# Cross-attention and expert layer: a new order of the first head pair's preparation, and a shorter, re-cut end of the routing

**Profiler page.** How to read it: one execution, slowest core, us unless ns; L and a number is a source line. 1 busy time by engine, 2 the same in 40 slices (tenths; PEclk the granted TensorE clock), 3 DMA queues, 4 the chain that set the end, 5 groups by cost and what they waited for, 6 DMA issues and landing times. The chain is left out here.

```text
span 1237.4 us, 33107 instructions
## 1 busy us (share of the span) xinstructions
PE 1088.0 (88%) x13015; PEld 711.1 (57%) x13015; DVE 982.7 (79%) x1789; ACT 729.3 (59%) x1297; POOL 648.3 (52%) x458
## 2 busy tenths in 40 slices
PE   1457999999999999999999999999969946999996
PEld 1323566566556656656665665666648932666663
DVE  5866999899899999989989999999945763555553
ACT  2524666666666666666666666666645632555553
POOL 1043783685477478368547646834449553333332
PEclk9686999999999999999999999999988976999999
DMA  8033331532423333252242333317536422332330
GB/s 274 1 95 79 83 92 49 132 82 64 124 72 92 87 86 88 54 130 80 68 119 78 93 80 91 84 41 219 195 115 225 166 86 76 55 56 50 59 53 10
DMA packets 104446, 117.02 MB, mean 95 GB/s; under 512 B 47389, under 2 KB 86494, under 8 KB 103006
## 3 DMA queue, kind: packets, MB, share of 16 engines
q1 hardware_dynamic: 91406, 100.01, 29.0%
q0 software_dynamic: 7152, 8.43, 3.8%
q10 hardware_dynamic: 5728, 6.38, 1.7%
HBM read 39.46 MB, written 36.87 MB: 62 GB/s over the span
## 5 line engine op out<-in xcount | busy, mean ns | idle before, releaser
L822 ACT ACTIVATE prob<-sc,key_bias 128x512 f32<-128x512 f32 x640 | 404.9, 683 | 154.9 <-PE sc L676 150.5
L950 DVE TENSOR_REDUCE part_max<-mx 128x1 f32<-128x427 f32 x768 | 418.4, 591 | 49.0 <-PE mx L693 49.0
L1092 POOL TENSOR_TENSOR prob_lo<-prob 128x1024 bf16<-128x1024 f32 x128 | 242.2, 1892 | 225.1 <-ACT prob L822 225.1
L962 DVE TENSOR_TENSOR prob_lo<-prob 128x1024 bf16<-128x1024 f32 x192 | 273.8, 1426 | 10.3 <-ACT prob L822 6.6
L720 PE MATMUL pv<-VV,prob 128*128 128x65 bf16 x2560 | 269.4, 193 | 3.7 <-POOL prob_lo L1092 3.5
L722 PE MATMUL pv<-VV,prob_lo 128*128 128x65 bf16 x2560 | 270.5, 196 | 0.0
L721 PE MATMUL pv<-VV,prob 128*128 128x64 bf16 x2560 | 269.3, 193 | 0.0
L720 PEld LDWEIGHTS pv<-VV,prob 128*128 128x128 bf16 x2560 | 240.6, 99 | 39.2 <-POOL prob_lo L1092 7.3
L721 PEld LDWEIGHTS pv<-VV,prob 128*128 128x128 bf16 x2560 | 238.1, 98 | 26.8 <-issue 0.6
L693 PE MATMUL mx<-K,Q 128*128 128x427 bf16 x768 | 238.4, 352 | 15.7 <-DVE K L1048 7.6
L675 PE MATMUL sc<-Q,K 128*128 128x512 bf16 x640 | 245.3, 383 | 0.6 <-ACT prob L822 0.6
(11 more groups left out here) (211 smaller groups left out, 1470.1 us busy)
## 6 DMA issues: line engine op xcount, KB each, us to landing
expert_inputs<-zeros SPq DMA_DIRECT2D x129, 129.0 KB, 2.7
we<-in_w_exp SPq DMA_DIRECT2D x8, 1536.0 KB, 7.8
Q<-we SPq DMA_DIRECT2D x45, 256.0 KB, 3.8
attention_out<-o_out SPq DMA_DIRECT2D x64, 128.0 KB, 1.9
o_in<-attention_out SPq DMA_DIRECT2D x16, 512.0 KB, 4.0
q32s<-q SPq DMA_DIRECT2D x126, 64.0 KB, 2.0
K<-we SPq DMA_DIRECT2D x48, 160.0 KB, 4.0
VV<-next_v SPq DMA_DIRECT2D x16, 322.5 KB, 3.8
```

Source lines behind the costliest of these rows:

```text
L822: act.activation(prob[:, s % PRING, j, :], sc[n % 2][:], ACT.Exp, bias=key_bias[:, t:t + 1], scale=HD ** -0.5).then_inc(exp_done, 1)
L950: dve.tensor_reduce(part_max[:, b_ % 2, qt, h:h + 1], mx[:, pl.part_banks(qt, h)[0]:pl.part_banks(qt, h)[-1] + 1, 0:pl.width], mybir.AxisL ...
L962: dve.tensor_tensor(prob_lo[:, s % PRING, 0:g, :], prob[:, s % PRING, 0:g, :], hi_half(prob[:, s % PRING, 0:g, :])[:, :, 1::2], ALU.subtra ...
L1092: pool.tensor_tensor(prob_lo[:, s % PRING, 0:g, :], prob[:, s % PRING, 0:g, :], hi_half(prob[:, s % PRING, 0:g, :])[:, :, 1::2], ALU.subtr ...
```

**Timings so far.**

| what | value |
|---|---|
| median of 3 runs | 1241.28 us (1240.6 to 1242.82) |
| the profiled execution's own time | 1239.33 us |
| its span | 1237.4 us |
| mean granted TensorE clock | 0.956 |
| TensorE matmul busy | 1088.0 us, 88% of the span |
| VectorE busy | 982.7 us, 79% |
| ScalarE busy | 729.3 us, 59% |
| GpSimd busy | 648.3 us, 52% |

**Reference program.**

```python
x = x + xattn(layernorm(x), ctx, ctx, length)      # 2048 queries, up to 1601 keys, 16 heads of 64
x = x + ffn(layernorm(x))                          # 8 experts, 2 of them per row

# xattn: q, k, v from layer-normed rows, rotary turn of q and k
q = rope(q_in @ Wq + bq); k = rope(k_in @ Wk + bk); v = v_in @ Wv + bv
scores = where(valid, (q @ k.T) / 8, -inf)
out = (softmax(scores) @ v) @ Wo + bo

# ffn
probs = softmax(xf @ gate_w.T); weights, idx = top_k(probs, 2); weights /= sum(weights)
out_all = (silu(xf @ w1.T) * (xf @ w3.T)) @ w2.T   # of the two chosen experts only
result = sum(weights * chosen outputs)
```

**Patch.** In the first pair: the rows of ones are written first, not just ahead of the maxima; each `turn` is ahead of the `low` of the unit before it; unit 4's low half goes from GpSimd to VectorE; half of the swaps of units 6 and 7 go from SyncE's to ScalarE's queue, and the other half is issued ahead of the second q chunk; a small Exp and the high halves of units 6 and 7 stand ahead of the scores. In the routing: place, weights and tables take fewer VectorE instructions with fewer waits between them; two high scatters go behind the low ones; part of TensorE's place and count sums is issued ahead of the last batch's choice; SyncE reads the registers of one tile, not of six, ahead of the first fetch; TensorE's warm-up has 24 matmuls, not 9, and no longer waits for the low scatters.

```diff
 # ScalarE, first pair
-                    for m in range(4):
+                    for m in range(3):
                         first_evacuate(m)
                         first_swap(m)
                     first_high(0)
+                    first_evacuate(3)
+                    first_swap(3)
+                    first_high(1)
                     first_evacuate(4)
                     first_swap(4)
-                    first_high(1)
...
-                    first_evacuate(6)
-                    first_evacuate(7)
+                    for m in range(6, 8):
+                        first_evacuate(m)
+                        first_swap(m)
+                    act.activation(exp_ready[:], key_bias[:, 0:1], ACT.Exp)
                     max_row(0, 0)
+                    first_high(6)
+                    first_high(7)
                     for s in range(LAG):
                         slot(0, s, False)
-                        if s == 0:
-                            first_high(6)
-                            first_high(7)
 # VectorE, first pair
+                    for a in range(2):
+                        dve.memset(K2[a][HD:HD + 1, :], 1.0).then_inc(ones_made, 1)
                     for m in range(6):
                         first_cosines(m)
-                        if m >= 2:
-                            first_low_k(m - 2)
...
                         if 1 <= m < 5:
                             first_turn(m - 1)
-                    for a in range(2):
-                        dve.tensor_copy(next_v[:, a, :, 2 * HD], validc[:])
...
+                        if m >= 2:
+                            first_low(m - 2)
+                    first_turn(4)
+                    first_v_low(0)
+                    first_low(4)
+                    first_turn(5)
+                    for v in range(1, pl.v_units):
                         first_v_low(v)
                     first_cosines(6)
                     first_cosines(7)
-                    for a in range(2):
-                        dve.memset(K2[a][HD:HD + 1, :], 1.0).then_inc(ones_made, 1)
...
                     first_turn(6)
+                    for b_, qt, h in pl.parts_of(-2):
+                        part(0, b_, qt, h)
                     first_turn(7)
-                    for b_, qt, h in pl.parts_of(-2) + pl.parts_of(-1):
+                    for b_, qt, h in pl.parts_of(-1):
                         part(0, b_, qt, h)
 # GpSimd, first pair
-                    first_low_q(4)
                     first_low_q(5)
 # SyncE, first pair
-                    for c in range(2):
-                        first_load_q((c,), first_q_loaded[c])
+                    first_load_q((0,), first_q_loaded[0])
+                    first_swap(6, (0,))
+                    first_swap(7, (0,))
+                    first_load_q((1,), first_q_loaded[1])
                     load_v(0, 0)
-                    first_swap(6, (0, 1))
-                    first_swap(7, (0, 1))
 # SyncE, experts
-                sp.wait_ge(owner_made, 1)
+                sp.wait_ge(tables_made, 2)
                 sp.sem_inc(load_turn, 1)
-                first = [place_of(i) for i in range(TURN)]
+                first = place_of(0)
                 for c in range(CH):
                     sp.wait_ge(scattered_low[c], 16 * QT)
-                for i in range(TURN):
-                    fetch(i, *first[i])
+                fetch(0, *first)
+                for i in range(1, TURN):
+                    fetch(i, *place_of(i))
 # GpSimd, scatters
+                EARLY = QT + 2
                 for c in range(CH - 2):
                     scatter_low(c)
-                    scatter_high(c)
+                    set_high(c)
+                    scatter_high(range(c * QT, min((c + 1) * QT, EARLY)))
                 for c in range(CH - 2, CH):
                     scatter_low(c)
...
+                scatter_high(range(EARLY, 2 * QT), True)
                 for c in range(CH - 2, CH):
-                    scatter_high(c, True)
+                    set_high(c)
+                    scatter_high(range(c * QT, (c + 1) * QT), True)
 # VectorE, end of the routing
                 place(2)
-                weights(2)
+                shares(2)
+                weigh_low(2)
                 keep_logits(3)
                 choose(3)
+                shares(3)
+                weigh_high(2)
                 place(3)
-                weights(3)
-                owners()
+                weigh_low(3)
+                tables()
+                weigh_high(3)
 # TensorE, end of the routing
-                places(3)
                 pe.wait_ge(x1_made, ST)
-                for t in range(ST):
-                    ins = pe.matmul(counts, ones_b[:], chosen[:, t, :], start=t == 0, stop=t == ST - 1)
-                ins.then_inc(counted, 1)
+                count_tiles(range(0, 3 * QT))
+                pe.wait_ge(pc_read, 3)
+                places_from(3, range(3 * QT), True)
+                pe.wait_ge(chosen_made, 4)
+                places_within(3, False)
+                count_tiles(range(3 * QT, ST)).then_inc(counted, 1)
...
                 pe.wait_ge(owner_made, 1)
-                pe.wait_ge(scattered_low[CH - 1], 16 * QT)
-                warm_up(9)
+                warm_up(24)
                 first = pe.value_load(owner[0:1, 0:1], min_val=0, max_val=E - 1)
```

More of the change, by code:

```diff
@@ L476, in _ @@
                 dve.tensor_tensor(ropek[:, 0, :], ropek[:, 0, :], invalid[:], ALU.add)
-                for n in range(C_TURNS, len(turns)):
+                for n in range(C_TURNS, len(turns) - 2):
                     low(n)
@@ L481, in _ @@
                 dve.tensor_tensor(bo_b[:], bias_bank[:, 0:D], bo_b[:], ALU.add).then_inc(bias_made, 1)
+                low(len(turns) - 2)
                 dve.wait_ge(bias_made, 1)
                 dve.tensor_scalar(bias_rows[:], bo_b[:], 2.0 / P, None, ALU.mult).then_inc(bias_made, 1)
+                low(len(turns) - 1)
                 dve.wait_ge(bias_made, 2)
@@ L557, in attend @@
         rden = sb("rden", [P, 2, QT])
+        exp_ready = sb("exp_ready", [P, 1])
         o_out = sb("o_out", [P, 2, QT, HD])
@@ L1297, in experts @@
         g8 = [sb(f"g8_{i}", [P, QT, E]) for i in range(3)]
-        pick = [sb(f"pick{i}", [P, QT, E]) for i in range(2)]
+        picks = sb("picks", [P, 2, QT, E])
+        pick = [picks[:, k] for k in range(2)]
+        picked_slots = sb("picked_slots", [P, 2, QT, E])
         top = sb("top", [P, 4, QT])
-        ew = sb("ew", [P, 4, QT])
+        ew = sb("ew", [P, 2, 4, QT])
         chosen = sb("chosen", [P, ST, E], BF16)
-        count = sb("count", [P, E])
         filled = sb("filled", [P, E, ST])
@@ L1330, in project_and_mix @@
     rank8, x_slots, zeroed = (have[k] for k in ("rank8", "x_slots", "zeroed"))
-    g8, pick, top, ew, chosen, before_b, ones_b, region, count, filled, tiles, tri = (have[k] for k in (
-        "g8", "pick", "top", "ew", "chosen", "before_b", "ones_b", "region", "count", "filled", "tiles", "tri"))
+    g8, pick, picks, picked_slots, top, ew, chosen, before_b, ones_b, region, filled, tiles, tri = (have[k] for k in (
+        "g8", "pick", "picks", "picked_slots", "top", "ew", "chosen", "before_b", "ones_b", "region", "filled", "tiles", "tri"))
     slot_of, slot_f, slot, first_low, ew_part, high_weight, ended, skipped, owner_f, owner = (have[k] for k in (
         "slot_of", "slot_f", "slot", "first_low", "ew_part", "high_weight", "ended", "skipped", "owner_f", "owner"))
-    scatter_f, scatters, row_f, tile_row = (have[k] for k in ("scatter_f", "scatters", "row_f", "tile_row"))
+    scatters, row_f, tile_row, tables_made = (have[k] for k in ("scatters", "row_f", "tile_row", "tables_made"))
     high_weighted, high_weights_set, scattered_low, scattered_high, owner_made = (have[k] for k in (
@@ L1579, in scatter_high @@
                     pool.wait_ge(high_weights_set, c + 1)
-                    for t in range(c * QT, (c + 1) * QT):
+                def scatter_high(tiles_, paced=False):
+                    for t in tiles_:
                         if paced and t % 2 == 0:
@@ L1620, in _, with note, then @@
                 chain = [0]
-                def then(ins):
+                def note(ins):
                     chain[0] += 1
                     ins.then_inc(picked, 1)
+                def then(ins):
+                    note(ins)
                     dve.wait_ge(picked, chain[0])
@@ L1645, in choose, with shares @@
                         then(dve.tensor_reduce(top[:, 3, :], g8[1][:], AX_X, ALU.max))
-                        then(dve.tensor_tensor(pick[k][:], g8[1][:], wide(3), ALU.is_equal))
+                        then(dve.tensor_tensor(pick[k], g8[1][:], wide(3), ALU.is_equal))
                         if k == 0:
-                            then(dve.scalar_tensor_tensor(out=g8[2][:], in0=pick[0][:], scalar=-3e38, in1=left,
+                            then(dve.scalar_tensor_tensor(out=g8[2][:], in0=pick[0], scalar=-3e38, in1=left,
```

(81 more changed lines are left out.)

34 lines of the change are left out of this document (16 added, 18 removed).

**Predicted.** Chains of short steps in two gaps, where no engine is full, were taken to set the pace. First pair 8 us plus routing's end 11 made 19; 18 off 1241.3 gave 1223 us, 8 in 10 between 1216 and 1232.

**Outcome.** Faster: a run takes 1.7% less time than it did.

The changed kernel takes 1219.5 us (median of 4 runs, 1219.4 to 1220.19) against 1240.99 us; the ratio is 0.9825, with a 95% interval of 0.9808 to 0.9842, so about 21.7 us less. The profiled execution took 1219.4 us with a span of 1217.5 us. That span is 19.9 us shorter than the one of before, whose profiled execution (1239.33 us) was a little faster than all of its timed runs.

The account below looks back on a forecast made before the run.

Parts of the forecast that it names:

- first pair: Preparation of the first pair: earlier maxima, table load off the path, no late Q chunk wait; 8 to 9 us, taken as 8.
- both gaps: First pair and routing's end: no engine is full, a chain of short steps sets the pace; 8 and 11 us.
- the start of the experts: Routing's end: fewer register reads and earlier scatters let the first expert fetch leave about 9 us earlier.
- give-back: Expert stage: later high scatters and stores may give a little back, so 18 us are taken instead of 19.
- Writing the rows of ones early: First pair: ones written in idle time and turns not behind low halves start the first maxima 4 to 5 us earlier.
- The table load of 1.28 us: First pair: the table load of 1.28 us leaves the path of the first exponential.
- the third: First pair: high halves of units 6 and 7 come far earlier, so the 2.57 us wait for late Q chunks goes.
- SyncE's twelve register reads: Routing's end, ahead of the first fetch: two reads at about 1.3 us instead of twelve at 7.8, 6.5 us less.
- The shortening of the routing: Routing's end: shorter steps and two high scatters moved behind bring the low scatters some 2.5 us forward.
- The clock at the first tile: First expert matmuls, at half clock before: a warm-up of 24 up to their start gives back about 2 us.
- The way to the other side: Expert stage: six fetched tiles run out before high scatters and first stores finish; TensorE stalls at half clock; 1245 us.

**Why the prediction was right, and which of its terms missed.**

The prediction was 1223 us with 1216 to 1232; 1219.5 was measured. Direction and size were right, and so was the reading that both gaps pass gains on: with the new preparation of the first pair alone the kernel took 12.5 us less (ratio 0.9899), so about 9 us are left for the passage from routing to experts. But three of its terms missed. The first pair was forecast at 8 us and gave more, the start of the experts at 9 us and gave more, and the give-back of "a little" was far larger. These misses partly cancel, and that the sum came so close is luck.

**First pair, 8 us forecast, 12.5 measured (10.3 to 14.9).** Writing the rows of ones early, and no longer holding the turns (the sums that finish q and k) behind the low halves of the unit before, was priced at 4 to 5 us together. The first block's maxima ended 5.1 us earlier (89.82 against 94.93 us), as forecast; with the rows of ones alone moved the kernel took 2.6 us less (1.0 to 4.2). The table load of 1.28 us did leave the path: it now runs at 84.26 us in an idle stretch. Up to the first exponential, 7.1 us were won (95.29 against 102.36 us). The mis-sized term is the third, that the wait of 2.57 us for the late Q chunks goes, and no more. From the first exponential to the first finished block another 5.7 us were won, and the place of the two late high halves, from which these chunks are made, accounts for most of it. With only these two put back behind the first scores, the first exponential was as early as in the changed kernel, but the first block came 5.2 us later, the attention stage ended 4.6 us later, and the kernel took some 3.7 us more (give or take 3.1). The wait on TensorE was one of several that hang on the same chunks: ScalarE stood still for 5.50 us behind it, and TensorE ran at a granted clock of 0.63 from 90 to 120 us, against 0.78 with the high halves put back and 0.91 in the changed kernel. A wait was priced by its own length and not by what followed it. That the forecast took 8 instead of the 8 to 9 of its terms, for overlap, went the wrong way as well. Chance has a part in these traces: another profile with the first pair of the kernel before had a clock of 0.71 in that stretch, a wait of 4.03 us on ScalarE, and its first block 2.3 us earlier. And the ones and the high halves make up about half of the 12.5 us; the new order of turns and low halves, the swaps and the early table load were never run one by one.

**Start of the experts, 9 us forecast.** Counted from the end of the attention stage, the first fetch left 11.1 us earlier and the first expert matmul came 11.85 us earlier. SyncE's twelve register reads took 7.8 us between the last table (1023.8 us) and the first fetch (1031.6). With only one tile's two reads ahead of the fetch, it left 1.8 us behind the last table, and the kernel took 8.1 us less (5.9 to 10.2) by this alone. That step was right, about 6 us; the rest of the 8.1 fits the clock of the first tile. The shortening of the routing was forecast at 2.5 us, by the end of the low scatters; the last of them was issued 5.5 us earlier, counted from the end of the attention stage (114.0 instead of 119.5 us behind it). That is the second mis-sized term. By these two traces 2.1 us of it are the last choice, which stands further ahead in VectorE's order, and 1.6 are the fewer steps of place and weights. The remaining 1.8 are a wait: before, VectorE stood still for 3.08 us ahead of the last batch's place, released by something that the profile doesn't name; in the changed kernel the place follows 1.5 instead of 3.3 us behind the choice, with other work in between. Whether the change removed this wait is not shown: in a kernel with the same new routing and the high halves put back, VectorE stood still for 1.93 us there. The first fetch then left 4.7 us behind the last table: the landing of the low scatters held it, as forecast, 3.6 us behind the issue of the last one (3.1 to 3.4 in four other profiles where the reads did not hold it).

**The clock at the first tile, 2 us forecast.** The first 12 expert matmuls took 2.87 instead of 4.65 us, 1.8 us less, right in size. That it reached the end is not shown. With a warm-up of 9 in the changed kernel these matmuls took 5.21 us, and the second tile started 3.5 us later, yet the profiled span was no longer (1216.8 against 1217.5 us); the times can't tell (1.7 us more, give or take 2.7). Nor are 24 matmuls needed where the work follows at once: with one tile's registers read ahead in the kernel before, a warm-up of 9 ended a microsecond ahead of the tile, and the 12 matmuls took 2.89 us. The Trainium skill, page "TensorE: Matmul & The Clock Gate", section "Wait — 56ns, not 53.3ns?", has 426.7 ns from start to start of 512-column matmuls at 1.2 GHz and 215.7 ns at 2.4 GHz. The trace agrees on the first: the weight loads of the warm-up stand 0.43 us apart up to 1009.97 us.

**The give-back, 1 us forecast, 5.4 us by the profiles.** The way to the other side was said to be that six fetched tiles are used up before the high scatters and the first stores are done, so that TensorE stalls; its price, an end at 1245 us, came without a sum. It happened, mildly. The last high scatter is issued at 1027.6 us and the first store leaves at 1031.48, 18.3 us behind the first expert matmul, and not 12.3 as before. The seventh tile's fetch waits for that store, and TensorE loses 1.9 us. From then on 37 of 39 stores wait for the one ahead of them, 4.66 us apart on average, so that the last leaves 4.4 us behind its rows instead of 0.8. TensorE ended its work 23.4 us earlier than before, the kernel 19.9. All eight profiles fit this. In the five where the first store leaves 11.9 to 13.2 us behind the first expert matmul, the last store leaves 0.8 us behind its rows; in the three where it leaves 18.3 to 19.6 us behind (the changed kernel, the one with the high halves put back, the one with a warm-up of 9), the last store waits for the one ahead and leaves 2.3 to 4.4 us late. How many stores wait on the way tells nothing (22 and 23 of 39 in the latter two, and 34 in a kernel whose last store was on time). With the high scatters of the changed kernel not paced, the last store was released by its rows again and the stage took 2 to 4 us less from its first matmul on, though the kernel as a whole took 6.9 us more, for what was lost ahead of that matmul. The clock did not fall in the stage, unlike what the way to the other side had it do. The Trainium skill, page "DMA: Bandwidth & Descriptors", section "Anatomy of one DMA — SWDGE (gpsimd) path", puts the fixed cost of a transfer issued by GpSimd at about 2.0 us, most of it the receipt of the write. Here a store that adds into DRAM takes 1.56 us to issue, and the next waits about 3 us behind that (2.0 us for the last one); the measured number is the larger, and it decides.

So the main cause of the 21.7 us is twofold, and measured: the first pair's preparation reaches the scores and its late Q chunks earlier (12.5 us alone), and the first expert fetch no longer waits for ten register reads that it doesn't need (8.1 us alone, some 2 of it clock). These two were each run on the kernel before and not together; if they add up, 1.1 us are left for all the rest, with an uncertainty of nearly 4 us. The rest of the routing's shortening, about 6 us by the traces, is then nearly all given back by the late chain of scatters and stores.

**What to carry to other kernels.**

Price a wait by what stands still behind it, not by its own length: late chunks with a wait of 2.57 us on TensorE cost some 3.7 us of the kernel's time (4.6 us by the traces), as ScalarE stood still behind them and TensorE's clock was lower in that stretch. When a stage is made to start earlier, ask which serial chain beside it (here scatters that must land before the first of 39 chained stores) does not start earlier by as much. And registers read for later work belong behind the first transfer, not ahead of it.

**What the runs showed of the hardware.**

- A register read on SyncE costs about 0.65 us (7.8 us for twelve), and the address of a fetch hangs on two of them. With the reads between them fetches follow each other at 1.8 us (five in 7.7 us), with registers at hand at 0.6 us (six in 3.4). In the changed kernel it is 1.5 us (six in 7.72): there the read of a tile's first row is made without the bounds that it had before, an edit that the diff leaves out.
- Ten scatters let go at 1.27 us apart, beside the first fetches, cost the start of the expert stage more than they gave: the kernel took 0.6% longer than with pairs paced by their landing. The idle time that shows it (5.42 us on VectorE, "remote") has no named cause; 3.08 us of the same kind stood in the kernel before, and 1.9 to 3.5 us in others, each time with scatters under way or just issued.
- One profile is no measure of a microsecond or two. The first block of a kernel with an unchanged first pair was done at 123.14 us in one profile and at 125.45 in another. From the end of the attention stage to the last table, the old routing took 121.1 to 123.9 us in four profiles and the new one 113.2 to 116.4.
